# Three graph attention layers on 8 cores: vectors and biases spread over the partitions, score columns as VectorE products, layer A's gates on GpSimd, a new order of work

## The edit

The transposed weights aren't loaded any more. The score columns are made on VectorE: the attention vector, spread to all partitions, is multiplied with the rows of W, and the sum along the row goes straight into W. The vectors of layer A and the source vectors of B are spread by TensorE, by products with a column of the identity; the target vectors of B, the vectors of C and both biases are spread by the DMA that loads them. GpSimd adds 1 to b1, sums the four parts of W2 before a single product for the column sums, makes layer A's gates, and normalises the first graph. VectorE takes the transposed weights' copy of head 3. ScalarE normalises the last graph's first row. The warm-up is 5 products instead of 15, and the lists of all engines are in a new order, of which the diff below shows the first steps.

```diff
-def gat_kernel(nc, x, xT, adj, adjT, w0, w0T, w1, w1T, w2, w2T, vectors, rows, out):
+def gat_kernel(nc, x, xT, adj, adjT, w0, w1, w2, vectors, target1, vectors2, b1, b2, out):
...
-        vec = sb("vec", [P, 16])
-        row = sb("row", [1, HD + D])
+
+        PIECE = {"A": 0, "B0": 4}
+        PIECES = vectors.shape[0]
+        vec = sb("vec", [P, P])
+        B.att = sb("attB", [P, 2, HD])
+        C.att = sb("attC", [P, 2, D])
         b1x = sb("b1x", [P, B.H, B.F + 2])
         b2x = sb("b2x", [P, D + 2])
-        A.WT = sb("WTA", [P, 2, A.KT * P])
-        B.WT = sb("WTB", [P, 4, B.KT * P])
-        C.WT = sb("WTC", [P, 2, C.KT * P])
+        WS = sb("WS", [P, 3, D + 2])
+        for L in LAYERS:
+            L.prod = sb("prod" + L.name, [P, 2, L.F])
...
+            def load_targets_b():
+                sp.dma_start(B.att[:, 1, :], target1.partition_broadcast(P)).then_inc(B.s_wld, DMA)
+
+            def load_vectors_c():
+                sp.dma_start(C.att[:, :, :], vectors2.partition_broadcast(P)).then_inc(C.s_wld, DMA)
+
+            def load_b1():
+                sp.dma_start(b1x[:, :, 2:B.F + 2], b1.partition_broadcast(P)).then_inc(s_b1l, DMA)
+
+            def load_b2():
+                sp.dma_start(b2x[:, 2:D + 2], b2.partition_broadcast(P)).then_inc(C.s_wld, DMA)
...
-            load_turned_weights(A)
             load_weights(A)
             load_xT(t0)
             load_adj(t0)
             load_residual(t0)
             load_xT(t1)
             load_adj(t1)
-            load_turned_weights(B)
+            load_targets_b()
             load_weights(B)
             load_adjT(t0)
+            load_b1()
             load_xT(t2)
             load_adj(t2)
             load_residual(t1)
@@ -221,9 +241,10 @@
             load_adj(t3)
             load_adjT(t1)
             load_residual(t2)
+            load_vectors_c()
+            load_b2()
+            load_weights(C)
             load_adjT(t2)
-            load_turned_weights(C)
-            load_weights(C)
             load_residual(t3)
             load_adjT(t3)
...
+            def finish_b1():
+                pool.wait_ge(s_b1l, DMA)
+                pool.tensor_scalar(b1x[:, :, 2:B.F + 2], b1x[:, :, 2:B.F + 2], 1.0, None, ALU.add).then_inc(s_b1x, 1)
+
+            def sum_weights():
+                pool.wait_ge(C.s_wld, C.loads * DMA)
+                pool.wait_ge(s_wab, C.cols)
+                pool.tensor_tensor(WS[:, 0:2, :], C.W[:, 0:2, 0, :], C.W[:, 2:4, 0, :], ALU.add).then_inc(s_wsum2, 1)
+                pool.wait_ge(s_wsum2, 1)
+                pool.tensor_tensor(WS[:, 2, :], WS[:, 0, :], WS[:, 1, :], ALU.add).then_inc(s_wsum2, 1)
+
+            def make_gate_a(t):
+                pool.wait_ge(s_adj[t.at], DMA)
+                pool.tensor_scalar(gate_a[t.at][:, :, :], adj_in[t.at][:, :, :], 0, -BIG, ALU.is_equal, ALU.mult)\
+                    .then_inc(s_gA, 1)
...
+            make_gate_a(t0)
+            make_gate_a(t1)
+            make_gate_a(t2)
+            make_gate_a(t3)
             rstd_first(t0)
+            normalise_first(t0)
             split_weights(B)
+            finish_b1()
+            rstd_first(t1)
             diagonal(t0)
-            rstd_first(t1)
             normalise_first(t1)
...
+            def copy_vectors(n, b):
+                act.wait_ge(s_att[n], 2)
+                nc.scalar.activation(B.att[:, 0, :], PS[b][:, :], ACT.Copy).then_inc(s_attc[n], 1)
...
+            def normalise_row(u, t):
+                act.wait_ge(s_rrs[u], 2)
+                y = y2[t.at][:, u, :]
+                nc.scalar.activation(y, y, ACT.Identity, bias=C.nm[t.at][:, u:u + 1], scale=C.rstd[t.at][:, u:u + 1])\
+                    .then_inc(s_rln[u], 1)
...
-            def score_columns(L, b):
-                dve.wait_ge(s_wsum, L.nth)
-                nc.vector.tensor_copy(L.W[:, :, :, 0:2],
-                                      PS[b][:, 0:L.KT * L.H * 2].rearrange("p (k h j) -> p k h j", k=L.KT, h=L.H))\
-                    .then_inc(s_wab, 1)
-
-            def finish_b1(b):
-                nc.vector.memset(b1x[:, :, 0:2], 0.0).then_inc(s_b1x, 1)
-                dve.wait_ge(s_b1r, 1)
-                nc.vector.tensor_scalar(b1x[:, :, 2:B.F + 2], PS[b][:, :].rearrange("p (h f) -> p h f", h=B.H), 1.0, None,
-                                        ALU.add).then_inc(s_b1x, 1)
+            def score_columns_a(j, b):
+
+                dve.wait_ge(A.s_wld, A.loads * DMA)
+                dve.wait_ge(s_att["A"], j + 1)
+                for k in range(A.KT):
+                    if j > 0:
+                        dve.wait_ge(s_wab, 2 * j + k - 1)
+                    nc.vector.scalar_tensor_tensor(out=A.prod[:, k, :], in0=A.W[:, k, 0, 2:D + 2], scalar=1.0,
+                                                   in1=PS[b][:, 0:D], op0=ALU.mult, op1=ALU.mult,
+                                                   accum_out=A.W[:, k, 0, j:j + 1]).then_inc(s_wab, 1)
+
+            def score_columns(L, k, heads, done):
+
+                dve.wait_ge(L.s_wld, L.loads * DMA)
+                if L is B:
+                    dve.wait_ge(s_attc["B0"], 1)
+                for h in heads:
+                    for j in range(2):
+
+                        dve.wait_ge(s_wab, done - 2)
+                        nc.vector.scalar_tensor_tensor(out=L.prod[:, j, :], in0=L.W[:, k, h, 2:L.F + 2], scalar=1.0,
+                                                       in1=L.att[:, j, h * L.F:(h + 1) * L.F], op0=ALU.mult,
+                                                       op1=ALU.mult, accum_out=L.W[:, k, h, j:j + 1]).then_inc(s_wab, 1)
+                        done += 1
 
             def finish_b2(b):
+
                 dve.wait_ge(s_cs, 1)
-                nc.vector.tensor_copy(b2x[:, :], PS[b][:, 0:D + 2]).then_inc(s_b2x, 1)
-
-            def make_gate_a(t):
-                dve.wait_ge(s_adj[t.at], DMA)
-                nc.vector.tensor_scalar(gate_a[t.at][:, :, :], adj_in[t.at][:, :, :], 0, -BIG, ALU.is_equal, ALU.mult)\
-                    .then_inc(s_gA, 1)
+                dve.wait_ge(s_pad, 3)
+                dve.wait_ge(C.s_wld, C.loads * DMA)
+                nc.vector.tensor_tensor(b2x[:, :], PS[b][:, 0:D + 2], b2x[:, :], ALU.add).then_inc(s_b2x, 1)
 
...
+            def weights_copy(h, b, t):
+                dve.wait_ge(B.s_pT[h], t.done)
+                if t.reuses:
+                    dve.wait_ge(B.s_agg[h], t.before)
+                nc.vector.tensor_copy(B.probT[h][t.slot][:, :, :], PS[b][:, :].rearrange("p (k n) -> p k n", k=NT))\
+                    .then_inc(B.s_p[h], 1)
...
+            score_columns_a(0, 0)
+            score_columns_a(1, 4)
+            least_row(A, 0, 2, t0)
+            least_row(A, 1, 2, t0)
+            score_columns(B, 0, (0, 1), 5)
+            least_row(A, 0, 4, t1)
+            least_row(A, 1, 4, t1)
+            score_columns(B, 0, (2, 3), 9)
+            inverse_sum(A, 1, 6, t0)
             inverse_sum(A, 0, 3, t0)
-            least_row(A, 0, 7, t1)
-            least_row(A, 1, 7, t1)
-            inverse_sum(A, 1, 0, t0)
+            score_columns(B, 1, (0, 1), 13)
+            make_gate_b(t0)
+            score_columns(B, 1, (2, 3), 17)
             residual_exp(0, 3, t0)
-            make_gate_b(t0)
+            residual_exp(1, 6, t0)
+            residual_sum(1, 6, t0)
...
-            def score_sums(L, b):
-
-                take_bank(b, [s_wab], L.cols)
-                pe.wait_ge(s_small, 2 * DMA)
-                pe.wait_ge(L.s_wtld, DMA)
-                first = {"A": 0, "B": 4, "C": 12}[L.name]
-                for k in range(L.KT):
-                    for h in range(L.H):
-                        parts = (h,) if L is B else range(2)
-                        o = (k * L.H + h) * 2
-                        for f in parts:
-                            last = nc.tensor.matmul(PS[b][:, o:o + 2], L.WT[:, f, k * P:(k + 1) * P],
-                                                    vec[:, first + 2 * f:first + 2 * f + 2],
-                                                    start=(f == parts[0]), stop=(f == parts[-1]))
-                last.then_inc(s_wsum, 1)
-
-            def bias_rows(b):
-                take_bank(b, [s_b1x], 2)
-                pe.wait_ge(s_small, 2 * DMA)
-                nc.tensor.matmul(PS[b][:, 0:HD], ones[0:1, :], row[:, 0:HD], start=True, stop=True).then_inc(s_b1r, 1)
+            def pick(i):
+
+                return ident[:, i:i + 1].to_broadcast([P, P])
+
+            def spread_half(n, j, b):
+
+                o = j * D if n == "B0" else 0
+                if n == "A":
+                    take_bank(b, [s_wab], 2 * (j + 1))
+                elif j == 0:
+                    take_bank(b, [s_attc["B0"]], 1)
+                pe.wait_ge(s_cst, CONSTANTS + 1)
+                pe.wait_ge(s_small, DMA)
+                for q in range(D // P):
+                    last = nc.tensor.matmul(PS[b][:, o + q * P:o + (q + 1) * P], pick(PIECE[n] + 2 * j + q), vec[:, :],
```

(308 more changed lines are left out.)

532 lines of the change are left out of this document (156 added, 376 removed).

## The program it belongs to

```python
def _L0_gnn_ref(h, adj, W, a):                      # layer A
    Wh = jnp.matmul(h, W)
    e_i = jnp.einsum('bnf,f->bn', Wh, a1)           # a = [a1, a2]
    e_j = jnp.einsum('bnf,f->bn', Wh, a2)
    e = jax.nn.leaky_relu(e_i[:, :, None] + e_j[:, None, :], negative_slope=0.2)
    attention = jax.nn.softmax(jnp.where(adj == 0, MASK_VAL, e), axis=2)
    return jax.nn.elu(jnp.matmul(attention, Wh))

def gat_layer(x, mask, W, a_src, a_dst, bias, concat):   # layers B and C
    xl = (x @ W).reshape(B, N, H, F)
    asrc = jnp.einsum('bnhf,hf->bnh', xl, a_src)
    adst = jnp.einsum('bnhf,hf->bnh', xl, a_dst)
    e = jax.nn.leaky_relu(asrc[:, :, None, :] + adst[:, None, :, :], 0.2)
    attn = jax.nn.softmax(jnp.where(mask[..., None], e, NEG_INF), axis=1)
    out = jnp.einsum('bsdh,bshf->bdhf', attn, xl)
    return (concatenated heads, or their mean) + bias

x = _layernorm(x + layer_A(x, adj, W, a))
h = elu(gat_layer(x, mask, W1, att_src1, att_dst1, b1, concat=True))     # B
h = gat_layer(h, mask, W2, att_src2, att_dst2, b2, concat=False)         # C
out = _layernorm(x + h)
```

## Baseline

| | before |
|---|---|
| median of 3 runs | 101.83 us (101.3 to 101.84) |
| the profiled execution, its own time | 102.27 us |
| its span on the slowest core | 100.5 us (all cores 99.1 to 100.5) |
| TensorE busy (products) | 92.2 us, 92% |
| ScalarE busy | 76.4 us, 76% |
| VectorE busy | 63.7 us, 63% |
| GpSimd busy | 44.0 us, 44% |
| moved by DMA | 8.01 MB |

### One profiled run, no edit

How to read it: one execution, slowest core, us unless ns; L and a number is a source line. 1 busy time by engine, 2 the same in 40 slices (tenths; PEclk the granted TensorE clock), 3 DMA queues, 4 the chain that set the end, 5 groups by cost and what they waited for, 6 DMA issues and landing times.

```text
span 100.5 us, 2035 instructions; the slowest of 8 cores (99.1 to 100.5 us)
## 1 busy us (share of the span) xinstructions
PE 92.2 (92%) x594; PEld 81.8 (81%) x594; DVE 63.7 (63%) x250; ACT 76.4 (76%) x208; POOL 44.0 (44%) x88
## 2 busy tenths in 40 slices
PE   4999789999999999999999999999999999998700
PEld 4996568988897899886999998999988899975400
DVE  0001343867886999777896994787623279948870
ACT  2300388779989999999999999999999995397000
POOL 4000000028305155998568661599673630170570
PEclk9999999999999999999999999999999999999998
DMA  0789999999700000000000000000200000003022
GB/s 22 227 203 302 274 323 307 234 267 332 226 8 3 0 7 0 0 0 0 0 3 7 3 0 0 0 0 23 91 0 0 0 0 0 0 7 104 3 104 104
DMA packets 8541, 8.01 MB, mean 80 GB/s; under 512 B 593, under 2 KB 8273, under 8 KB 8530
## 3 DMA queue, kind: packets, MB, share of 16 engines
q1 hardware_dynamic: 8384, 7.87, 26.7%
q10 hardware_dynamic: 146, 0.01, 0.1%
HBM read 6.83 MB, written 1.05 MB: 78 GB/s over the span
## 4 chain that ended last, share of the span: by engine, by line
PE 87%; POOL 3%; issue 2%; DVE 2%; ACT 1%; POOLq 1%
PE PS L1046 14%; PE PS L1036 12%; PE PS L983 12%; PE PS L996 11%; PE PS L1018 7%; PE PS L960 6%; PE PS L1008 6%; PE PS L969 5%; PE PS L935 4%; PE PS L1025 4%; PE PS L953 2%; PE PS L1055 2%; POOL y L284 1%; PE PS L943 1%; ACT PS L380 1%
## 5 line engine op out<-in xcount | busy, mean ns | idle before, releaser
L291 POOL TENSOR_SCALAR probB<-probB,rdenB 128x256 f32<-128x256 f32 x32 | 14.9, 479 | 9.3 <-DVE rdenB L651 9.3
L399 ACT ACTIVATE probB<-probB,aminB 128x256 f32<-128x256 f32 x32 | 16.6, 559 | 0.0
L1046 PE MATMUL PS<-probTB,VB 128*128 128x256 f32 x64 | 16.4, 381 | 0.0
L624 DVE CUSTOM_DVE_ANT_0 probB<-PS,gate_bc 128x256 f32<-128x256 f32 x32 | 12.0, 419 | 3.6 <-ACT PS L380 3.0
L264 POOL TENSOR_TENSOR rstdA<-veA,power 128x2 f32<-128x2 f32 x4 | 2.8, 709 | 25.2 <-DVE nmA L668 25.2
L380 ACT ACTIVATE PS<-PS,VB 128x256 f32<-128x256 f32 x32 | 13.1, 484 | 0.2 <-PE PS L1008 0.2
L1046 PEld LDWEIGHTS PS<-probTB,VB 128*128 128x128 f32 x64 | 11.0, 190 | 1.0 <-issue 0.2
L299 POOL TENSOR_TENSOR inlC<-hidT,inhC 128x512 fp32r<-128x512 f32 x6 | 7.7, 1288 | 6.4 <-ACT inhC L453 6.4
L996 PE MATMUL PS<-WhC,inhC 128*128 128x258 f32 x32 | 10.2, 318 | 0.0
L412 ACT ACTIVATE probTB<-PS 128x512 f32<-128x512 f32 x16 | 10.1, 655 | 0.0
L373 ACT ACTIVATE VA<-PS 128x258 f32<-128x258 f32 x8 | 3.0, 391 | 9.3 <-PE PS L969 9.2
(11 more groups left out here) (105 smaller groups left out, 238.4 us busy)
## 6 DMA issues: line engine op xcount, KB each, us to landing
xTin<-x_t SPq DMA_DIRECT2D x4, 256.0 KB, 6.6
adj_in<-adj SPq DMA_DIRECT2D x4, 256.0 KB, 6.9
xres<-x SPq DMA_DIRECT2D x4, 256.0 KB, 7.8
adjT_in<-adj_t SPq DMA_DIRECT2D x4, 256.0 KB, 8.3
out<-y SPq DMA_DIRECT2D x3, 256.0 KB, 2.8
WTB<-L_gnn_W_t SPq DMA_DIRECT2D x1, 512.0 KB, 8.5
WB<-L_gnn_W SPq DMA_DIRECT2D x2, 256.0 KB, 8.6
WTC<-L_gnn_W_t SPq DMA_DIRECT2D x1, 512.0 KB, 9.3
```

Source lines behind the costliest of these rows:

```text
L291: last = pool.tensor_scalar(p, p, B.rden[t.at][:, k, h:h + 1], 1.0, ALU.mult, ALU.mult)
L399: last = nc.scalar.activation(p, p, ACT.Exp, bias=B.amin[t.at][:, k, h:h + 1], scale=-1.0, accum_out=den[t.at][:, k, h:h + 1])
L624: return nc.vector.tensor_tensor_reduce(out=L.prob[h][t.slot][:, k, :], in0=PS[b][:, o:o + N], in1=(gate_a if L is A else gate_bc)[t.at][: ...
L1046: last = nc.tensor.matmul(PS[b][:, o:o + N], B.V[t.slot][:, k, h, 2:B.F + 2], B.probT[h][t.slot][:, k, :], start=(k == 0), stop=(k == NT - 1))
```

## Forecast, written ahead of the run

TensorE was taken to set the pace from 9.83 to about 91 us, with ScalarE almost as full. From 101.8 us, 8.5 us of gain (5.5 on TensorE, about 3 at the start) and 3.5 us of new waits gave 96.8 us, range 93.5 to 100.5.

## Timing with the edit

Slower: a run takes 3.1% more time than it did.

The changed kernel is slower: 105.29 us (median of 4 runs, 104.8 to 105.84) against 101.84 us, a ratio of 1.031 with a 95% interval of 1.026 to 1.036. The predicted time was 96.8 us. Some executions of every kernel here fall into a slower state with a lower clock on one die, and the ratios leave them out while the medians do not: without them the change took 104.8 to 105.23 us, and the kernel before with two spreads added, told further down, 106.86 and 108.22 us.

The account below looks back on a forecast made before the run.

Parts of the forecast that it names:

- the loads were counted as gone: Load queue at the start: WA goes first instead of second; the sum has no term for the spread transfers.
- The gain at the start: Before the first projection: 5 warm-up products, WA first, four VectorE products; begins at 6.5 to 7 us, about 3 us earlier.
- The TensorE saving of 5.5 us: TensorE from 9.83 to about 91 us: score sums of layers B and C, 1.68 us each, and column sums, 2.1 us, go.
- The give-back of 3.5 us: New waits on VectorE, which takes copies and score products and was already busy 13.17 of 15 us from 25 to 40 us.
- the tail: VectorE and GpSimd steps after about 91 us: stays near 9 us; one row's normalisation on ScalarE saves at most 0.4.
- The warning in the prediction: VectorE limits from 10 to 45 us, B's weights late, first products at 0.217 us a pass: about 103 us; slower 0.08.

## Review

### Why the prediction was wrong

**The main cause.** Two of the added transfers spread one row of memory (2 KB each: layer B's target vectors, and its bias b1) to all 128 partitions, and they stand in the load queue ahead of the third graph's features. With only these two read from 128 rows of their own instead, same bytes and order, the kernel took 100.1 us instead of 105.29 us, 1.7% faster than before instead of 3.1% slower. In the old kernel the same two transfers, added and read by nothing, raised the time from 102.07 to 108.3 us; read from 128 rows they raised it to 103.56 us. The price of the repeated row is thus 4 to 5 us of the kernel's time in either kernel, as near as runs that scatter by 1 to 3 us can tell.

**The step that failed: the loads were counted as gone.** The prediction took the transposed weights out of the load queue, let the first weights land sooner, and gave the four spread transfers no time at all. By bytes that looked fair: 7.59 MB were moved instead of 8.01. But between 10 and 15 us a late core got 159 to 176 GB/s in the change, and 275 to 299 GB/s was the range of all cores once each partition had its own row. b1 took 10.0 to 11.7 us from issue to landing on the four late cores and 7.5 to 8.2 us on the early ones, and behind it the third graph's features, issued at 9.05 us, landed at 20.97 us on one late core. On another TensorE ran out of work and its granted clock fell to 0.50, which cost that core about 6.9 us against an early one: 4.0 us of waits and 2.9 us at half clock.

The Trainium skill ("DMA: Bandwidth & Descriptors", Rules for kernel authors) says that a source may repeat, and that a zero-stride dimension of fewer than 16 copies in front confines a transfer to few DMA engines. Here there are 128 copies, and the trace agrees that the engines were busy: a share of 0.82 to 0.94 on the late cores between 10 and 15 us, at 159 to 176 GB/s, and 0.98 where another core moved 82 GB/s later on. Busy engines did not mean a fast transfer.

**The gain at the start was right as a step and wrong as a term of the sum.** The first projection was forecast for 6.5 to 7 us and began at 6.9 to 7.2 us, instead of 8.5 to 9.8 us. But the 3 us were booked as if they reached the end. They don't where a later transfer sets the pace: on a late core the last products with layer A's attention weights started at 40.2 us, where they had started at 33.1 to 34.4 us before. Even on the earliest core they started at 33.4 us.

**The TensorE saving of 5.5 us was mostly there.** Behind layer A's last products the forecast had layer C's score sums and the column sums gone, 1.68 + 2.1 = 3.8 us. From there to the end it took 62.8 us on an early and on a late core alike, against 66.1 us before, so 3.3 us came. Layer B's score sums (1.68 us), which stood ahead of this cut, are gone as well. So four of the eight cores ended at 96.2 to 96.9 us against 99.1 to 100.5 us before. The metric is the slowest core, and that one was late.

**The give-back of 3.5 us had the right size on an early core, by luck, and was too small for the slowest.** It was booked for VectorE as a full engine between 25 and 40 us. On the earliest core the stretch from the first projection to layer A's last products took 33.4 - 6.9 = 26.5 us. It had been 34.4 - 9.8 = 24.6 us, of which 1.7 us of layer B's score sums had gone: 3.6 us were given back, all of it before 33.4 us. The chain of waits of that core runs mostly through short steps of ScalarE between 16 and 25 us, and ScalarE was busy for 5.00 of 5 us from 20 to 25 us, VectorE for 4.28. So the engine and the stretch were mostly others, and that the size fits is luck. VectorE's order has a part too: products of layer B's score columns wait for weights and target vectors (2.3 us on the earliest core, 4.6 us on a late one) ahead of layer A's next minimum, so a late transfer also holds a graph whose own data is there.

With all or the two early spreads read from 128 rows the kernel still took 100.1 to 100.5 us, 3.3 to 3.7 us over the forecast. About 2 us of that is the start of the slowest core, which the prediction had at 7 us for all: there TensorE waited 1.4 to 1.7 us for the small load of layer A's vectors (0.2 us on the earliest core), began the first projection at 8.1 to 8.4 us, and took 2.7 to 3.1 us for its eight passes instead of 2.0 us. Another 0.9 us is the tail, 63.2 us behind layer A with all spreads from 128 rows where the forecast had 66.1 - 3.8 = 62.3 us. No run took these terms out one by one.

**The warning in the prediction came near the size and had part of the cause.** It named VectorE as the limiter and fewer warm-up products as the reason for slow first ones, at about 103 us. Slow first passes did come, but only on some cores: on one of the eight the first projection took 3.27 us, on the others 2.0 to 2.2 us. No run brought the ten warm-up products back, so that their lack is the reason is not shown. The larger loss came at 20 us, after TensorE had stood idle for lack of data. With 16 filler products around that gap the granted clock stayed at 1.00 in that stage on every core and the kernel took 103.37 us, 1.9 us less than the change in spite of 3.4 us more work. The Trainium skill ("TensorE: Matmul & The Clock Gate", Part 1) puts it so: "the default state is throttled, and activity releases the throttle." The trace agrees: on a late core the granted clock was 0.50 in the stage after the one in which TensorE was busy for 1.49 of 5 us.

**The gates on GpSimd did not make the late cores.** They take 1.92 us each there instead of 0.42 us. With them back on VectorE the cores were as far apart as before and the changed kernel took 108.53 us. In that run one gate in four took 2.25 to 2.47 us on VectorE, beside GpSimd's split of layer B's weights, so what the gates on GpSimd cost by themselves stays open.

### What to carry to other kernels

Count what a new transfer does to those queued behind it, not only whether its own data is in time: a small vector spread from one row of memory can hold the queue as several times its bytes would, so place it behind the loads that the critical engine needs, or give each partition its own row. Compare all cores before reading one core's chain: the same program that ends at 96 us on one core and at 103 us on another is waiting for something shared or late. A gap of TensorE ahead of dense work can cost twice, as it did here: once as a wait and once as a lower granted clock. And when work that covered the start is cut, look at which small load the critical engine then meets first.

### What the runs showed that was not expected

- A spread of one row kept the DMA engines' share at 0.98 while 82 GB/s were moved; with a row for each partition the same core moved 322 GB/s at a share of 1.02 in the same stage. Whether the repeated address within a core or between cores is what slows it was not tried.
- Which cores are late changes from run to run, on either die: in one run cores 1, 3, 4 and 7, in another mainly 0 and 6. But nearly always it is one of two neighbours. In six executions of the change the cores of a pair (0 and 1, 2 and 3, 4 and 5, 6 and 7) ended 2.5 us or more apart in 22 of 24 cases. In the profiled one the first of such a pair got 267, 245, 166 and 277 GB/s between 10 and 15 us and the second 176, 159, 256 and 172 GB/s; between 20 and 25 us it was the other way round (82, 194, 314 and 109 against 315, 292, 72 and 253 GB/s). With a row for each partition all eight got 275 to 299 GB/s in the first of these stages. This hints at something that two cores share; no run tested it.
- Adding useless TensorE work made the kernel 1.9 us faster.
- Moving the four gates back to VectorE cost 3.2 us. One of them took 2.25 to 2.47 us there instead of 0.42 us: on every core it stood in the same stretch as GpSimd's 2.38 us split of layer B's weights, and on the earliest two cores TensorE waited 2.4 and 2.6 us for the step behind it.
